# Loading and splitting expert 0's first weight quarter ahead of the feed-forward stage

**Profiler page.** The page is one execution under the profiler, slowest core; times in us unless marked ns, Lnnn a source line. Parts: engine busy times, 40 slices in busy tenths (PEclk is TensorE's granted clock), DMA queues, the critical chain, the costliest instruction groups (busy, mean ns, idle before and its releaser), DMA issues. The chain is left out here.

```text
span 4085.9 us, 58963 instructions
## 1 busy us (share of the span) xinstructions
PE 3687.8 (90%) x22074; PEld 3398.7 (83%) x22074; DVE 2525.8 (62%) x5028; ACT 2020.1 (49%) x4025; POOL 261.4 (6%) x215
## 2 busy tenths in 40 slices
PE   6899999999999999893799999579999999998757
PEld 6799999989999999762799999569999999997545
DVE  5377777666666666547444444337777777776555
ACT  3455555555555555411344454236666666655133
POOL 0000000000000000020021121000000000000235
PEclk9899999999999999895899999789999999997768
DMA  5544444444443434132444444332323233221454
GB/s 173 166 140 150 154 143 147 145 132 115 130 117 109 113 109 114 51 104 73 141 124 144 128 126 121 110 117 87 99 69 98 72 96 98 68 71 28 111 156 124
DMA packets 275604, 467.06 MB, mean 114 GB/s; under 512 B 49105, under 2 KB 185425, under 8 KB 263033
## 3 DMA queue, kind: packets, MB, share of 16 engines
q1 hardware_dynamic: 262264, 443.43, 35.4%
q0 software_dynamic: 13056, 19.86, 2.7%
HBM read 290.35 MB, written 101.76 MB: 96 GB/s over the span
## 5 line engine op out<-in xcount | busy, mean ns | idle before, releaser
L68 PE MATMUL a_up<-c_hi,weights 128*128 128x362 f32 (+1 forms) x3072 | 861.6, 335 | 19.0 <-DVE a_k_low L914 19.0
L856 ACT ACTIVATE a_probs<-a_sc,a_neg_max 100x722 f32<-100x722 f32 x501 | 432.7, 864 | 679.2 <-DVE a_neg_max L940 679.0
L68 PE MATMUL a_up<-weights,c_hi 128*121 128x512 f32 x2304 | 725.0, 396 | 0.0
L68 PEld LDWEIGHTS a_up<-c_hi,weights 128*128 128x128 f32 x3072 | 558.8, 190 | 20.5 <-DVE a_k_low L914 19.9
L68 PE MATMUL a_up<-c_lo,weights 128*128 128x362 f32 (+1 forms) x1536 | 505.2, 329 | 0.0
L68 PEld LDWEIGHTS a_up<-weights,c_hi 128*121 128x121 f32 x2304 | 423.0, 184 | 90.4
L68 PE MATMUL a_up<-weights,c_lo 128*121 128x512 f32 x1152 | 475.6, 413 | 13.7 <-PEq L108 12.0
L940 DVE TENSOR_REDUCE a_neg_max<-a_sc 100x1 f32<-100x722 f32 x501 | 452.5, 903 | 47.3 <-PE a_sc L784 47.0
L840 ACT ACTIVATE a_kx<-a_up,a_bk 128x362 fp32r<-128x362 f32 (+1 forms) x768 | 387.2, 560 | 147.4 <-PE a_up L68 147.1
L947 DVE TENSOR_TENSOR a_pt<-a_tp,a_pt 121x600 fp32r<-121x600 f32 x512 | 397.8, 777 | 59.7 <-ACT a_pt L862 51.0
L792 PE MATMUL a_tp<-ident,a_probs 100*121 100x100 f32 x3072 | 413.8, 272 | 13.6 <-DVE a_probs L932 13.6
(11 more groups left out here) (273 smaller groups left out, 6249.7 us busy)
## 6 DMA issues: line engine op xcount, KB each, us to landing
f_w_raw<-in_L_w SPq DMA_DIRECT2D x80, 1024.0 KB
c_hi<-ctx_parts SPq DMA_DIRECT2D x32, 1452.0 KB, 6.9
c_lo<-ctx_parts SPq DMA_DIRECT2D x32, 1452.0 KB, 11.7
a_q_in<-queries SPq DMA_DIRECT2D x512, 50.0 KB, 2.2
c_raw<-in_ctx_t SPq DMA_DIRECT2D x16, 1452.0 KB, 6.8
ctx_parts<-c_hi SPq DMA_DIRECT2D x16, 1452.0 KB, 5.0
ctx_parts<-c_lo SPq DMA_DIRECT2D x16, 1452.0 KB, 8.8
a_kx<-a_k_low SPq DMA_DIRECT2D x256, 90.5 KB, 2.2
```

Source lines behind the costliest of these rows:

```text
L68: last = nc.tensor.matmul(out, w, m, start=(first and n == 0), stop=(final and n == len(todo) - 1))
L856: nc.scalar.activation(probs[:, k % 2, 0:NK].rearrange("p (a n) -> p a n", a=2), scores_at(k, last)[0:NQ, :, 0:KH], ACT.Exp, bias=neg_max[ ...
```

**Timings so far.**

| what | value |
|---|---|
| time, median of 3 runs | 4095.63 us (4093.77 to 4099.96) |
| profiled execution, its own time | 4087.65 us |
| its span in the profile | 4085.9 us |
| TensorE busy, share of the span | 90% |
| VectorE, ScalarE, GpSimd busy | 62%, 49%, 6% |
| output stage of layer 0, second half | 1840 to 1878 us |
| routing, layer 0 | 1878 to 1954 us |
| routing, layer 1 | 3893 to 3929 us |

**Reference program.**

```python
x = x + _L0_xattn_ref(_layernorm(x), ctx_1024, ctx_1024, ...)
x = x + _L0_ffn_ref(_layernorm(x), ...)   # each expert takes its 400 best rows, W1 512x2048, gelu, W2
x = x + _L1_xattn_ref(_layernorm(x), ctx_1024, ...)
x = x + _L1_ffn_ref(_layernorm(x), ...)   # each row goes to its best expert, at most 200 rows, W1 512x512, relu, W2
```

**Change tried.** The first quarter of expert 0 is loaded in the second half of the output stage, into buffers that live on through the feed-forward stage. ScalarE makes its high parts and GpSimd its low parts in the routing stage, in the region `weights`, which then serves as the even one of the two split buffers. The feed-forward stage starts with the load of the second quarter; all counts of splits are shifted by one quarter.

```diff
 output_stage, second half, SyncE
                     sp.dma_start(rows(acc, slice(0, D)), x_all[:]).then_inc(stored, 16)
+                    w1_raw, w2_raw, _ = ahead_w
+                    sp.dma_start(w1_raw[:], w1[0, :, 0:TW].rearrange("(c p) n -> p c n", p=P)).then_inc(w_in, 16)
+                    sp.dma_start(w2_raw[:], w2[0, 0:TW, :].rearrange("(c p) n -> p c n", p=P)).then_inc(w_in, 16)
...
+                    sp.wait_ge(w_in, 32)
 route_stage, ScalarE
                 if gated:
                     for b in range(NB):
                         nc.scalar.activation(xn[:, b], xn[:, b], ACT.Copy, scale=gate[:, b:b + 1]).then_inc(scaled, 1)
+                for raw, high in ((w1_raw, even[0]), (w2_raw, even[2])):
+                    for c in range(DC):
+                        nc.scalar.activation(high[:, c], raw[:, c], ACT.Copy).then_inc(w_hi_done, 1)
 route_stage, GpSimd, behind its constants
+                for n, (raw, high, low) in enumerate(((w1_raw, even[0], even[1]), (w2_raw, even[2], even[3]))):
+                    for c in range(DC):
+                        pool.wait_ge(w_hi_done, n * DC + c + 1)
+                        nc.gpsimd.tensor_tensor(low[:, c], raw[:, c], f32(high[:, c]), ALU.subtract).then_inc(w_lo_done, 1)
+                pool.wait_ge(w_lo_done, 2 * DC)
 both feed-forward stages, SyncE
-                load(0, 0)
                 load(0, 1)
...
-                            sp.wait_ge(w1_lo_d, (e * NQD + q + 1) * FQ)
-                            sp.wait_ge(w2_lo_d, (e * NQD + q + 1) * FQ)
+                            sp.wait_ge(w1_lo_d, (e * NQD + q) * FQ)
+                            sp.wait_ge(w2_lo_d, (e * NQD + q) * FQ)
                             load(i, u + 2)
 both feed-forward stages, ScalarE
-                for c in range(FQ):
-                    w_high(0, 1, c)
                 x_high(0, 0)
 ffn_stage, VectorE (the same with w_low in ffn_stage_turned)
-                for c in range(FQ):
-                    w1_low(0, 0, c)
                 x_low(0, 0)
 ffn_stage, GpSimd
                 gather(0)
                 gather(1)
-                w2_low(0, 0)
 two_layers_kernel
+                even = [weights[:, i].rearrange("p (c n) -> p c n", c=DC) for i in range(4)]
+                ahead_w = (mid.enter_context(nc.sbuf_tensor(f"w1_even{n}", [P, DC, TW], F32)),
+                           mid.enter_context(nc.sbuf_tensor(f"w2_even{n}", [P, DC, TW], F32)), even)
```

More of the change, by code:

```diff
@@ L988, in _, with output_stage @@
                 batches(program)
-def output_stage(nc, tag, ident, x_rows, weights, T, bo, attended, wg, bg_cols, acc, table, logits_t, logits, gated, keep):
+def output_stage(nc, tag, ident, x_rows, weights, T, bo, attended, wg, bg_cols, acc, table, logits_t, logits, gated, keep, ahead_w, w1, w2):
     x_all, xn, zero, gate, gates, stored = keep
@@ L1120, in output_stage @@
             shifted, gates_ready, rows_ready = it.sem("shifted"), it.sem("gates_ready"), it.sem("rows_ready")
-            soft_ready = it.sem("soft_ready")
+            soft_ready, w_in = it.sem("soft_ready"), it.sem("w_in")
             with nc.Block() as block:
@@ L1209, in _, with route_stage @@
                     last.then_inc(lt_done, 1)
-def route_stage(nc, tag, ident, logits_t, logits, choose, slots, capacity, slot_rows, table, gated, keep):
+def route_stage(nc, tag, ident, logits_t, logits, choose, slots, capacity, slot_rows, table, gated, keep, ahead_w):
     x_all, xn, zero, gate, gates, stored = keep
+    w1_raw, w2_raw, even = ahead_w
     NS = slots // NQ
@@ L1242, in route_stage @@
         consts, zero_made, scaled = st.sem("consts"), st.sem("zero_made"), st.sem("scaled")
+        w_hi_done, w_lo_done = st.sem("w_hi_done"), st.sem("w_lo_done")
         if choose == "tokens":
@@ L1453, in _, with ffn_stage @@
                     last.then_inc(hot_used, 1)
-def ffn_stage(nc, tag, ident, table, acc, slot_rows, w1, b1_cols, w2, b2, slots, act_func):
+def ffn_stage(nc, tag, ident, table, acc, slot_rows, w1, b1_cols, w2, b2, slots, act_func, ahead_w):
     NS = slots // NQ
@@ L1466, in ffn_stage @@
         st = Stage(nc, ctx, tag)
[L1467 to L1470, removed]
+        w1_even, w2_even, even = ahead_w
+        w1_raw = (w1_even, st.sb("w1_raw", [P, DC, FQ * P], F32))
+        w2_raw = (w2_even, st.sb("w2_raw", [P, FQ, D], F32))
+        w1_hi, w1_lo = (even[0], st.sb("w1_hi", [P, DC, FQ * P], F32R)), (even[1], st.sb("w1_lo", [P, DC, FQ * P], F32R))
+        w2_hi, w2_lo = (even[2], st.sb("w2_hi", [P, FQ, D], F32R)), (even[3], st.sb("w2_lo", [P, FQ, D], F32R))
         b1 = st.sb("b1", [P, E * FT], F32)
@@ L1514, in load @@
                     cols = slice(q * FQ * P, (q + 1) * FQ * P)
-                    sp.dma_start(w1_raw[:, par], w1[bass.ds(e, 1), :, cols].rearrange("o (c p) n -> p (o c) n", p=P)
+                    sp.dma_start(w1_raw[par][:], w1[bass.ds(e, 1), :, cols].rearrange("o (c p) n -> p (o c) n", p=P)
                                  ).then_inc(w_in[par], 16)
-                    sp.dma_start(w2_raw[:, par], w2[bass.ds(e, 1), cols, :].rearrange("o (c p) n -> p (o c) n", p=P)
+                    sp.dma_start(w2_raw[par][:], w2[bass.ds(e, 1), cols, :].rearrange("o (c p) n -> p (o c) n", p=P)
                                  ).then_inc(w_in[par], 16)
                 sp.dma_start(b1[:], b1_cols).then_inc(b_in, 16)
-                load(0, 0)
                 load(0, 1)
@@ L1552, in w2_low @@
                     for c in range(FQ):
-                        pool.wait_ge(w2_hi_d, n * FQ + c + 1)
-                        nc.gpsimd.tensor_tensor(w2_lo[:, par, c], w2_raw[:, par, c], f32(w2_hi[:, par, c]),
+                        pool.wait_ge(w2_hi_d, (n - 1) * FQ + c + 1)
+                        nc.gpsimd.tensor_tensor(w2_lo[par][:, c], w2_raw[par][:, c], f32(w2_hi[par][:, c]),
                                                 ALU.subtract).then_inc(w2_lo_d, 1)
@@ L1588, in w_high @@
                 def w_high(par, uses, c):
-                    act.wait_ge(w_in[par], uses * 32)
-                    nc.scalar.activation(w1_hi[:, par, c], w1_raw[:, par, c], ACT.Copy).then_inc(w1_hi_d, 1)
-                    nc.scalar.activation(w2_hi[:, par, c], w2_raw[:, par, c], ACT.Copy).then_inc(w2_hi_d, 1)
-                for c in range(FQ):
-                    w_high(0, 1, c)
+                    act.wait_ge(w_in[par], (uses if par else uses - 1) * 32)
+                    nc.scalar.activation(w1_hi[par][:, c], w1_raw[par][:, c], ACT.Copy).then_inc(w1_hi_d, 1)
+                    nc.scalar.activation(w2_hi[par][:, c], w2_raw[par][:, c], ACT.Copy).then_inc(w2_hi_d, 1)
                 x_high(0, 0)
@@ L1626, in w1_low @@
                 def w1_low(n, par, c):
-                    dve.wait_ge(w1_hi_d, n * FQ + c + 1)
-                    nc.vector.tensor_tensor(w1_lo[:, par, c], w1_raw[:, par, c], f32(w1_hi[:, par, c]),
+                    dve.wait_ge(w1_hi_d, (n - 1) * FQ + c + 1)
+                    nc.vector.tensor_tensor(w1_lo[par][:, c], w1_raw[par][:, c], f32(w1_hi[par][:, c]),
                                             ALU.subtract).then_inc(w1_lo_d, 1)
-                for c in range(FQ):
-                    w1_low(0, 0, c)
                 x_low(0, 0)
@@ L1681, in second @@
                         if f == 0:
-                            pe.wait_ge(w2_lo_d, (e * NQD + q + 1) * FQ)
+                            pe.wait_ge(w2_lo_d, (e * NQD + q) * FQ)
                         pe.wait_ge(h_lo_d, m + 1)
@@ L1687, in second @@
                             rows = slice(s * NQ, (s + 1) * NQ)
-                            ops = three_passes((h_hi[:, f % 2, rows], h_lo[:, f % 2, rows]), (w2_hi[:, par, f], w2_lo[:, par, f]))
+                            ops = three_passes((h_hi[:, f % 2, rows], h_lo[:, f % 2, rows]), (w2_hi[par][:, f], w2_lo[par][:, f]))
                             for k, (w, mv) in enumerate(ops):
@@ L1697, in program @@
                         par = (ep * NQD + q) % 2
-                        pe.wait_ge(w1_lo_d, (e * NQD + q + 1) * FQ)
+                        pe.wait_ge(w1_lo_d, (e * NQD + q) * FQ)
                         for f in range(FQ):
@@ L1702, in program @@
                             product(nc, hp[f % 2][:], [
-                                ((w1_hi[:, par, c, cols], w1_lo[:, par, c, cols]), (xe_hi[:, ep, c], xe_lo[:, ep, c]))
+                                ((w1_hi[par][:, c, cols], w1_lo[par][:, c, cols]), (xe_hi[:, ep, c], xe_lo[:, ep, c]))
                                 for c in range(DC)]).then_inc(h_done, 1)
@@ L1712, in _, with ffn_stage_turned @@
                 experts(program)
-def ffn_stage_turned(nc, tag, ident, table, acc, slot_rows, w1, b1_cols, w2, b2_cols, slots, act_func):
+def ffn_stage_turned(nc, tag, ident, table, acc, slot_rows, w1, b1_cols, w2, b2_cols, slots, act_func, ahead_w):
     NS = slots // NQ
@@ L1885, in w_low @@
                 def w_low(n, par, c):
-                    dve.wait_ge(w1_hi_d, n * FQ + c + 1)
```

(17 more changed lines are left out.)

**Forecast.** The prediction saw TensorE waiting at the feed-forward starts and VectorE carrying the routing chain, blocked by GpSimd. Terms -1.2 - 4.6 + 8.5 + 5 = +7.7 us, taken as +7: 4102.5 us, between 4093 and 4110.

**After the run.** Run time stayed within half a per cent, up by 0.20%.

The kernel took 4105.1 us after the change (median of 15 runs, 4102.77 to 4108.75), against 4097.04 us for the kernel before in the same sessions: 1.0020 times, 95% interval 1.0013 to 1.0027, that is 8.1 us slower. The profiled execution took 4104.17 us, its span was 4102.4 us.

What follows compares the result with a forecast made beforehand.

Steps and rivals of the forecast that it cites:

- Layer 0's routing loses 8.5 us.: Layer 0's routing: GpSimd's eight subtractions, worth 9.9 us, block the start of VectorE's threshold search; 8.5 us counted, a few operations slipping through.
- Layer 1's routing loses about 5 us, since 4 to 5 hide behind the stores to the table.: Layer 1's routing: the subtractions meet VectorE's one-hot masks; some 4 to 5 us hide behind table stores, about 5 remain.
- strongest way to the other side: Routing, not slower: mask operations do not wait for GpSimd, the search loses only about 4 us; sum -1.8, about 4094 us.
- The first product of layer 1 comes 4.6 us earlier, that of layer 0 1.2.: Feed-forward starts, splits gone: layer 1's 7.71 us to first product becomes about 3.1; layer 0 gains about 1.2 of 1.84 idle.
- The gathered rows land no earlier.: Feed-forward starts: gathers gain nothing, since second and third weight quarters are requested at once and 4 MB still compete.
- The loads fit behind the stores of the output stage.: Output stage: the added loads fit behind the store of the rows; no term in the sum.

**Why the prediction was right.**

The forecast was 7.7 us slower in its sum, 7 as the likeliest; 8.1 was measured (4097.04 to 4105.1 us). **The main cause is that GpSimd's eight subtractions, given in the routing stages to an engine that was idle there, hold up the VectorE operations that they meet, and VectorE carries the routing chain.** Layer 0's routing lost 9.6 us by it and layer 1's 4.1, against gains of 1.3 and 5.5 us at the first products of the feed-forward stages. Without the subtractions, with all else of the change in place and the low parts replaced by copies of ScalarE, the kernel took 4090.38 us, 5.7 us less than before; the same copies and subtractions put alone into the kernel before made it 4107.2 us, 11.1 more.

- *Layer 0's routing loses 8.5 us.* It lost 9.6. The forecast let a few operations slip through; in fact VectorE's first operation of the stage waited for all eight, 9.82 us in place of 0.23. The forecast's premise, that VectorE's operations on SBUF and GpSimd's subtractions exclude each other, was too broad, and the size of this term was partly luck: with the eight subtractions done twice, the second eight met the next steps of the same search and cost 3.8 us, since one-operand steps on 128x1 did not wait (0.15 us) and the operations that did wait waited for one subtraction at most. The Trainium skill, "SBUF — State Buffer", section "SBUF: two separate sides", says that GpSimd and certain VectorE operations share a pair of SBUF ports under a lock that the one that starts first keeps for its whole instruction. The trace agrees on the blocking, with waits of up to one subtraction of 1.23 us for most operations; that one operation waits through eight, as this first one did, the section does not say.
- *Layer 1's routing loses about 5 us, since 4 to 5 hide behind the stores to the table.* It lost 4.1. The building of the one-hot masks stretched by 8.5 us (20.00 to 28.50), as eight masks lasted about 1.3 us in place of 0.24, one beside each subtraction. That used up the slack: the gap between VectorE's end and the next stage shrank from 5.7 to 1.4 us, so 4.4 us were hidden. The forecast's strongest way to the other side, masks that do not wait for GpSimd, is not what happened.
- *The first product of layer 1 comes 4.6 us earlier, that of layer 0 1.2.* From the start of their stages they came 5.5 and 1.3 us earlier: in layer 1 the path from transpose to product fell from 7.71 to 2.80 us and the gathered rows were there 0.6 us sooner. The forecast put the old 7.71 us down to ScalarE and VectorE splitting the weights. The trace of the kernel before shows GpSimd in it too, with the same collision: beside GpSimd's four low parts of W2, VectorE's last three of W1 took 4.70 us, where in layer 0, with no GpSimd subtraction beside them, they followed each other every 0.60 us. How much of the 4.9 us gained this was, no run separates.

```profile
3942.53 6.29 POOL L1554 TENSOR_TENSOR f_w_lo<-f_w_raw,f_w_hi 128x512 fp32r<-128x512 f32 x4 [6.29 <-ACT f_w_hi L1592]
...
3943.00 4.70 DVE L1628 TENSOR_TENSOR f_w_lo<-f_w_raw,f_w_hi 128x512 fp32r<-128x512 f32 x3 [0.35 <-ACT f_w_hi L1591]
```

- *The gathered rows land no earlier.* By the start of the first transpose this was right in layer 0 (15.2 us after the stage's start in both) and 0.6 us out in layer 1 (11.2 against 11.8).
- *The loads fit behind the stores of the output stage.* Right: the second half of that stage, with the loads in it, kept its 37.7 and 39.2 us.
- *Left out of the sum:* the rest of layer 0's feed-forward stage, 1.7 us longer. Most experts there take about 0.27 us more, in all four measured kernels with the new buffers and in neither of the two with the old ones. One expert, before and after (stretch, its length, busy us of TensorE, its weight loads, VectorE, ScalarE and GpSimd, granted clock as a share of full speed, DMA share, GB/s):

```profile
2057.88:2134.05 76.17, 74.18 (x418) 72.66 (x417) 33.32 (x56) 37.94 (x74) 13.80 (x10) 1.00 0.46 133
```

```profile
2066.91:2143.34 76.43, 74.37 (x418) 72.85 (x417) 33.38 (x56) 37.96 (x74) 13.32 (x10) 1.00 0.45 132
```

TensorE is busy 0.2 us longer with the same matmuls, at the full granted clock. Whether the place of the buffers or the order of the loads does that was not tried.

The terms of the forecast were out by 0.1 to 1.1 us each, and the one left out by 1.7; that they nearly cancelled was luck (1.1 and 1.7 us too little loss, 0.9 too much, 1.0 too little gain). The method, reading what two engines cost each other where they already met (four subtractions of 4.94 us, a VectorE operation of 4.77 us inside them), found the right cause.

**What to carry to other kernels.**

Before moving work to an idle engine, look for a place in the trace where that engine already runs beside the one that carries the chain: a VectorE operation of 0.37 us that lasts 4.77 beside GpSimd tells that the idle engine is not free. Here the same eight subtractions held up layer 0's routing by 9.6 us on idle GpSimd, and by 3.1 us on VectorE, the busy engine itself, placed where it waited for TensorE. The place differed along with the engine; GpSimd at that place was not measured. And where a stage ends on a store, a delay of its compute is charged only beyond that slack: 8.5 us of stretch cost 4.1.

**What the runs showed of the hardware.**

VectorE can be shut out for a whole batch of GpSimd operations: one operation waited 9.82 us through eight of 1.23 us each, and in layer 1's experts, before and after the change, one that takes 0.37 us elsewhere lasted 4.77 and 4.78 us beside four. Most operations in the routing stages waited for one subtraction at most. In layer 1 eight masks, which otherwise follow each other every 0.16 us, came one to a subtraction, every 1.22 us: eight times the difference is the 8.5 us that was lost. In layer 0, beside a second batch begun 0.08 us after the first, five operations waited 0.3 to 1.1 us each, 3.8 us together. Why some operations wait through a whole batch, and these for one subtraction, was not settled.

In the same stretch VectorE's one-operand steps on 128x1 kept their 0.15 us while two-operand steps of that size waited (0.96 us in place of 0.16). The Trainium skill, "GPSIMD Engine Reference", section "Specifications", names as the operations that contend those with two SBUF inputs or in a mode that uses both ports; the trace agrees for the two-operand steps. In which mode the masks and the first operation ran, which have one operand and waited, no run shows.
